# Two orders changed in a vision-transformer layer: score products against transposes on TensorE, exponentials against mixes on ScalarE

## The edit

On TensorE, each slot now issues the score products of pair s+2 ahead of the post products of pair s-1. On ScalarE, the step "softmax" issues the exponentials of pair s+1 ahead of the two mixes of pair s. The instructions themselves, their number and their shapes stay as they are, and so do the waits in front of each.

```diff
@@ TensorE, core(s, ...)
+                if s + AHEAD < NP or not last:
+                    score_products(*later(s, AHEAD, order))
                 if not (s == 0 and first):
                     post_products(*before(s, order, prev))
-                if s + AHEAD < NP or not last:
-                    score_products(*later(s, AHEAD, order))
@@ ScalarE, background(step, ...)
                 if step == "softmax":
-                    normalise_mix(at["slot"], at["order"])
                     if at["more"]:
                         exponentials(*later(at["slot"], 1, at["order"]))
+                    normalise_mix(at["slot"], at["order"])
```

## What the kernel has to compute

```
x    = layernorm(h)
dots = 10 * l2norm(x Wq) . l2norm([mem_k, x Wk])        # per head, 256 x 260
dots = W_pre_th mixed over the heads                     # "score products" in the kernel
dots = causal mask; keep the top 64 of each row
attn = softmax(dots)
attn = W_post_th mixed over the heads                    # "mixes" and "post products" in the kernel
out  = ((attn . [mem_v, x Wv]) * head_scale * sigmoid(x Wg + bg)) Wo
h    = h + out
h    = h + relu(layernorm(h) w1 + b1) w2 + b2
```

## The kernel as it stood

| what | value |
|---|---|
| time, median of 3 runs | 535.47 us (535.31 to 536.72) |
| profiled execution, its own time | 539.37 us |
| its span, slowest core (core 0) | 537.5 us; the cores lie between 527.1 and 537.5 us |
| busy, share of the span: TensorE / VectorE / ScalarE / GpSimd | 87% / 83% / 54% / 33% |
| 120 to 180 us: TensorE / VectorE / ScalarE busy | 50.03 / 56.42 / 36.21 of 60 us, granted clock 0.69 |
| 300 to 360 us: TensorE / VectorE / ScalarE busy | 57.11 / 53.94 / 36.08 of 60 us, granted clock 0.97 |
| 420 to 480 us: TensorE / VectorE / ScalarE busy | 45.07 / 57.15 / 32.57 of 60 us, granted clock 0.86 |
| 480 to 537 us: TensorE / VectorE / ScalarE busy | 49.95 / 37.17 / 15.66 of 57 us, granted clock 0.94 |

### Profiler output for the unedited kernel

One profiled execution on the slowest core, in us unless ns is written; L12 is line 12 of the kernel. 1 busy time (PEld: TensorE's weight loads), 2 busy tenths in 40 slices (PEclk: granted clock), 3 DMA queues, 4 the chain that ended last, 5 costly groups with the idle time before them and its releaser, 6 DMA issues. The chain is left out here.

```text
span 537.5 us, 9992 instructions; the slowest of 8 cores (527.1 to 537.5 us)
## 1 busy us (share of the span) xinstructions
PE 469.1 (87%) x2604; PEld 344.4 (64%) x2604; DVE 446.6 (83%) x2290; ACT 290.9 (54%) x947; POOL 178.6 (33%) x354
## 2 busy tenths in 40 slices
PE   8878879999777999897789998998699598678997
PEld 6657645677553647675667656876587356357796
DVE  4426847999979799989989799989999999899932
ACT  3333764766665256487675367476882455545211
POOL 6362532312824233136711433137511211331001
PEclk9976788888765799899889999899899799689899
DMA  5951212201011311111011411111021101310000
GB/s 188 272 168 31 71 25 36 34 13 27 0 22 24 79 21 23 20 23 23 9 21 24 104 22 19 24 25 24 9 33 40 17 15 17 49 20 1 2 21 20
DMA packets 26440, 21.69 MB, mean 40 GB/s; under 512 B 9540, under 2 KB 25092, under 8 KB 26384
## 3 DMA queue, kind: packets, MB, share of 16 engines
q1 hardware_dynamic: 22280, 15.69, 15.3%
q10 hardware_dynamic: 4104, 5.37, 3.1%
HBM read 10.83 MB, written 1.05 MB: 22 GB/s over the span
## 5 line engine op out<-in xcount | busy, mean ns | idle before, releaser
L1520 DVE MAX8 cut<-work 128x8 f32<-128x132 f32 (+20 forms) x588 | 180.9, 364 | 0.4
L1514 DVE MATCH_REPLACE8 work<-cut,work 128x132 f32<-128x132 f32 (+20 forms) x492 | 166.9, 363 | 0.0
L642 POOL TENSOR_TENSOR scores<-scores,future 128x8 f32<-128x8 f32 x128 | 26.4, 227 | 210.8 <-ACTq L1185 209.5
L818 PE MATMUL pt_ps<-mix_n,probs 128*128 128x128 f32 (+15 forms) x400 | 72.5, 308 | 25.6 <-ACT mix_n L1209 25.6
L818 PEld LDWEIGHTS pt_ps<-mix_n,probs 128*128 128x128 f32 (+15 forms) x400 | 48.5, 168 | 56.1 <-ACT mix_n L1209 37.0
L1209 ACT ACTIVATE mix_n<-post_mix,inv_total 128x128 f32<-128x128 f32 x128 | 44.4, 394 | 44.9 <-DVE inv_total L1546 36.5
L1223 ACT COPY pt<-pt_ps 128x128 f32<-128x128 f32 (+16 forms) x196 | 40.6, 264 | 45.3 <-PE pt_ps L818 42.2
L655 POOL TENSOR_TENSOR by_row<-by_row,k_rows 128x480 f32<-128x480 f32 (+14 forms) x64 | 49.4, 772 | 32.8 <-DMA by_row<-dots 32.8
L803 PE MATMUL score_ps<-by_row,pre_mix 128*128 128x232 f32 (+16 forms) x136 | 52.7, 479 | 4.7 <-POOL by_row L655 4.4
L905 PE MATMUL bank<-k_t,q_t 64*128 64x132 f32 (+1 forms) x256 | 44.0, 428 | 12.1 <-ACT wide L1387 6.5
L1514 DVE MATCH_VALUE_LOAD work<-cut,work 128x8 f32 x492 | 53.0, 108 | 0.4
(11 more groups left out here) (193 smaller groups left out, 830.5 us busy)
## 6 DMA issues: line engine op xcount, KB each, us to landing
x_in<-in_x_dram ACTq DMA_DIRECT2D x3, 768.0 KB, 5.9
w_sb<-in_L_ffn_w_dram SPq DMA_DIRECT2D x2, 1024.0 KB, 17.3
by_row<-dots SPq DMA_DIRECT2D x8, 130.0 KB
wq_sb<-in_L_attn_Wq_dram ACTq DMA_DIRECT2D x1, 1024.0 KB, 12.0
wk_sb<-in_L_attn_Wk_dram ACTq DMA_DIRECT2D x1, 1024.0 KB, 14.4
wv_sb<-in_L_attn_Wv_dram SPq DMA_DIRECT2D x1, 1024.0 KB, 10.7
wo_sb<-in_L_attn_Wo_dram SPq DMA_DIRECT2D x1, 1024.0 KB, 18.1
wg_sb<-in_L_attn_Wg_dram SPq DMA_DIRECT2D x1, 1024.0 KB, 15.8
```

The lines of the kernel that those rows point to most:

```text
L818: last_mm = pe.matmul(pt_ps[k][0:j1 - j0, P * t:P * t + P], probs[:, s % 2, k, j0:j1], mix_n[:, s % 2, k, :], start=True, stop=True)
L1514: dve.match_replace(wrk[k], cut8[:, s % 2, k, :], src[k] if r == 1 else wrk[k], TAKEN).then_inc(block_step[k], 1)
L1520: dve.max(cut8[:, s % 2, k, :], wrk[k]).then_inc(block_step[k], 1)
```

## Forecast, written ahead of the run

VectorE mostly bounds 120 to 480 us, sharing one stretch with TensorE, which carries the end. 18 waits x 0.65 = 12 us, two thirds lost, leaves 4: 535.5 - 4 = 531.5 us, range 526 to 537.

## On the chip

The edit cost 2.8% of the run time.

The changed kernel takes 551.70 us (median of 4 runs, 549.08 to 551.91) against 535.99 us before on the same chip (median of 4). The ratio is 1.0278, with a 95% interval from 1.0251 to 1.0304: 15.7 us slower. The profiled execution took 551.91 us with a span of 550.0 us on its slowest core, core 2; the cores lie between 539.3 and 550.0 us.

A forecast was written before the change was run, and what follows sets the result against it.

The forecast's parts named there:

- strongest way to a slower time: On TensorE, score products waiting for scaled rows, or running 1 us, delay transposes: 0.15 us in each of 64 slots, ending at 541 us.
- the gain's 4 us: What the forecast left of VectorE's 12 us of saved idle time after taking two thirds as lost again.
- the price of the late mixes: Mixes up to 1 us later where ScalarE is late; with TensorE-limited stretches, this loses two thirds of the 12 us.
- the gain, 12 us of VectorE's idle time: VectorE's 18 waits for exponentials, 16.1 us in all, each shortened by about 0.65 us when exponentials precede mixes on ScalarE.
- The single wait that the forecast took as its example: Near 313 us VectorE idles 0.89 us for a short pair's exponentials; starting about 1.4 us sooner, they remove this wait.
- 54 to 57 us in two of the three: VectorE busy 54 to 57 of every 60 us in two of three stretches between 120 and 480 us.

## Afterwards

### Why the prediction was wrong

The forecast was 531.5 us, 4 us faster; measured were 551.7 us, 15.7 us slower, outside the range of 526 to 537 us.

**The main cause** is that the score products, now first in TensorE's order, wait for rows that GpSimd has not yet scaled, and hold the transposes back. TensorE's wait for these rows went from 1.9 us in 3 waits to 27.7 us in 16, and ScalarE's wait for the transposes behind it, where it can copy no scores and do no exponentials, from 38.2 to 78.3 us. The runs bear it out. With TensorE's half of the change alone the kernel was slower by a ratio of 1.0157 (1.0035 to 1.0279). With both halves but a score operand that is always ready the ratio was 0.9981 (0.9906 to 1.0057). With TensorE's half and such an operand, the cores with a granted clock of 0.91 and above took 523.7 us against 531.1 us before: the same order, without the wait, is a gain. The operand by itself, in the order of before, gave 0.9 us on such cores.

**The step that failed first** was the price of the wait for rows. The sum behind the forecast has no term for it; it stands only in the forecast's strongest way to a slower time, at 0.15 us in each of 64 slots. The way was the right one: it named score products that wait for their scaled rows and hold the transposes back. But it was priced by no row, and its sum is off too: it calls the gain's 4 us lost and still starts from 531.5 us; from 535.5 us its 9.6 us end at 545 us, not 541. The trace of before had the price: in the slot at 415 us the mask starts at 414.73 and the rows are scaled at 416.18 us, 1.45 us later, and the score product behind the transposes still waits 0.30 us for them. The small wait of the rows before (1.9 us in 3 waits) was small because the transposes and their wait for the mixes filled that time. Moved ahead, the wait shows, 1.7 us a time in the mean of 16 waits, 27.7 us in all, and it can come back in the next slot, since the rows of the next product follow from the copy of the scores of this one. In the changed kernel at 427 us it does: 2.42 us, and 2.30 us for the next product. The prediction read the wait as it stood in the old order and not the readiness of the operand in the new one.

**The second step that failed** was the price of the late mixes. The forecast took two thirds of its 12 us of gain, 8 us, as lost to the mixes that come later and to stretches where TensorE is the limit, and no row gives that share; that the mixes come up to 1 us later was right. With the exponentials ahead of the mixes only where the next pair is a long one, the cores with a clock of 0.91 and above took 539.9 us against 530.8 us, and TensorE waited 35.4 us for mixes against 25.1 us before. A long pair's exponentials take 0.88 us, and VectorE does not need them at once (in the changed kernel at 427 us they start at 427.52 and VectorE's cut reads them at 431.82), while TensorE stands waiting for the mixes: one engine's slack was served ahead of another's need. How much of this loss is the wait and how much the lower granted clock behind it is not separated. With ScalarE's half alone, six cores of the profiled execution have the same longer wait of 1.98 or 1.99 us near 190 us; the one whose clock stayed up there, core 1, ended at 533.5 us, the other five at 537.3 to 542.1 us (the last two cores had a mean clock of 0.86 and are left out).

**The third** was the gain, 12 us of VectorE's idle time at 0.65 us for each of 18 waits for exponentials. The single wait that the forecast took as its example, VectorE's behind the MAX8 of a short pair, did go, from 0.89 us to none. But over the changed kernel these waits fell only from 13.4 us to 10.6 us on core 2 (8.8 + 1.8), since the exponentials wait behind late transposes and score copies. With the exponentials ahead only where the next pair is short, where the forecast gain lay, the waits fell to 9.4 us and the time stayed: a ratio of 1.0006 (0.9965 to 1.0048). Against four microseconds less of waiting for exponentials stand 2.4 us more of VectorE waiting for scores and 4.3 us more of TensorE waiting for mixes.

**What held**: the work and its busy times hardly changed. VectorE is the fuller engine in two of the three stretches, in the changed kernel too (core 2: 57.08 us busy against TensorE's 41.70 from 120 to 180 us, 53.38 against 43.14 from 420 to 480, but 51.61 against 55.84 from 300 to 360); the forecast's "54 to 57 us in two of the three" takes its 54 from the third. And score products that need not wait are a good filler for TensorE's wait for the mixes: with TensorE's half and the operand always ready it was 17.0 us, against 28.5 us with that operand in the order of before.

**What stays open.** The parts don't add: on the cores compared, 10.0 us for TensorE's half and 6 us for ScalarE's alone, but 9.4 us for both. Without the row wait they nearly do: against the kernel before with the same operand, TensorE's half gives 6.5 us (523.7 us against 531.1, less the operand's own 0.9) and both halves cost 0.3 us, so that ScalarE's half eats the gain of TensorE's. A likely reason, not tested, is that with the row wait the late mixes are hidden in it: TensorE waits 8.0 us for mixes in the changed kernel, 37.6 us with ScalarE's half alone. How much the change costs once the row wait is gone is settled only between 0.3 us (these cores) and 1.6% (the ratios). The slowest core, which sets the time, lost more than the cores compared did: 15.7 us against 9.4. The 20 of the changed kernel's 32 cores with a granted clock under 0.91 took 545.05 us in the median, the 12 above it 541.7 us; whether the lower clock makes a core late or longer waits lower its clock was not separated. A third buffer for the rows, or scaling them earlier, which might let the change gain, was not tried.

### What to carry to other kernels

When an instruction is moved ahead of another on an engine that works in program order, ask when its operands are ready in the new place, from the producer's end in the trace, and not how long it waits now: a short wait before the move may only mean that what stood in front of it hid the wait. A filler belongs in front of a wait only if it can itself start at once, all the more where the next filler's operand depends on this one's result, because then the delay can repeat in the next slot. And of two pieces of work on a third engine, put first the one whose consumer is waiting, not the one whose consumer has rounds of its own work left.

### What the hardware showed that was not expected

A wait of TensorE of 1 to 2 us can be followed by a lower granted clock that costs about the same again. In the run with ScalarE's half alone, core 2, the engine was busy for 2.68 of the 4 us from 188 us and 1.33 of the next 2 us, and then the granted clock fell; columns are the stretch, its length, the busy time of each engine, the clock, the DMA share and GB/s:

```profile
192.00:194.00 2.00, 1.33 (x6) 0.52 (x6) 2.00 (x10) 1.42 (x5) 0.00 (x0) 0.96 0.00 0
194.00:197.00 3.00, 3.00 (x18) 0.92 (x18) 1.35 (x7) 1.96 (x8) 0.71 (x3) 0.50 0.03 4
```

In the kernel before, the same work on core 2:

```profile
191.00:193.00 2.00, 1.81 (x13) 0.65 (x17) 2.00 (x11) 1.76 (x8) 0.00 (x0) 1.00 0.00 0
193.00:196.00 3.00, 3.00 (x25) 1.69 (x18) 2.03 (x11) 2.45 (x10) 0.70 (x3) 1.00 0.15 17
```

At 0.50, which is 1.2 GHz, 16 small products (L992) took 1.89 us instead of 1.05, and the score products ahead of them 1.39 us instead of 1.03: 1.20 us for 1.02 us of longer wait. The Trainium skill, TensorE: Matmul & The Clock Gate, section "What's actually happening", says that the array's clock is gated to half its rate according to how busy the engine has been; this pair of cores agrees, with 0.50 behind the emptier stretch and 1.00 behind the fuller one. But how busy such a stretch was does not settle it alone. Core 1 of the same run with ScalarE's half alone did the same work behind the same wait of 1.99 us, busy for 2.65 of 4 us and 1.36 of the next 2 us, and kept its clock; its 16 products took 1.05 us:

```profile
189.00:191.00 2.00, 1.36 (x6) 0.52 (x6) 2.00 (x10) 1.39 (x5) 0.70 (x2) 1.00 0.00 0
191.00:194.00 3.00, 3.00 (x24) 1.68 (x24) 1.69 (x9) 2.33 (x9) 0.70 (x3) 1.00 0.08 10
```

On cores 0, 2, 3, 4 and 5 of that execution, all with the wait of 1.98 or 1.99 us, the products took 1.71 to 1.89 us. So the same program with the same wait can keep its clock on one core and lose it on the next. The changed kernel shows it too: between 76 and 82 us core 2 (span 550.0 us) was granted 0.50 and core 0 (541.2 us) 1.00, though from 64 to 68 us both were busy for much the same time (2.94 and 2.93 of 4 us) and from 68 to 72 us core 2, already at 0.50, for longer (3.01 against 2.42). Behind it VectorE of core 2 waited 10.8 us for scores, its longest wait.
